# Patch statistics on ScalarE's accumulated outputs, and the value product as six passes of split halves

**Profiler page.** How to read it: one execution, slowest core, us unless ns; L and a number is a source line. 1 busy time by engine, 2 the same in 40 slices (tenths; PEclk the granted TensorE clock), 3 DMA queues, 4 the chain that set the end, 5 groups by cost and what they waited for, 6 DMA issues and landing times.

```text
span 633.0 us, 16239 instructions
## 1 busy us (share of the span) xinstructions
PE 600.7 (95%) x6184; PEld 540.8 (85%) x6184; DVE 549.9 (87%) x1104; ACT 392.7 (62%) x700; POOL 259.3 (41%) x448
## 2 busy tenths in 40 slices
PE   5699999999999999799679999999999999999997
PEld 3578888888888887689679999999999999999986
DVE  5888888888888888758699999999999999999993
ACT  3535454353544536545978878788777778877760
POOL 1575666666566675714122233233333232212220
PEclk9899999999999999889989999999999999999999
DMA  8871313113131201022345555565555654555550
GB/s 234 243 275 53 102 53 90 62 54 98 51 101 51 77 32 46 12 72 65 73 81 113 118 109 117 116 129 116 112 110 113 126 114 96 107 101 101 117 117 13
DMA packets 28521, 62.82 MB, mean 99 GB/s; under 512 B 3800, under 2 KB 14600, under 8 KB 27832
## 3 DMA queue, kind: packets, MB, share of 16 engines
q0 software_dynamic: 7776, 28.32, 23.8%
q1 hardware_dynamic: 19816, 33.49, 17.2%
q10 hardware_dynamic: 880, 0.36, 0.2%
HBM read 28.97 MB, written 4.85 MB: 53 GB/s over the span
## 4 chain that ended last, share of the span: by engine, by line
PE 83%; DVE 8%; ACT 5%; issue 2%; DMA 1%; POOL 1%; SPq 0%; POOLq 0%; DVEq 0%; ACTq 0%
PE ps_o L1552 9%; PE ps_s L1363 5%; PE ps_s L225 5%; PE ps_s L227 5%; PE ps_s L226 5%; PE ps_yl L1391 3%; PE ps_o L1452 3%; PE ps_x L1398 3%; PE ps_s L1541 3%; PE ps_s L1342 3%; PE ps_yl L225 3%; PE ps_o L1459 3%; PE ps_yl L226 3%; PE ps_o L1518 3%; PE ps_yl L227 3%; PE ps_o L1354 3%
## 5 line engine op out<-in xcount | busy, mean ns | idle before, releaser
L702 POOL DMA_DIRECT2D coef<-pair x36 | 31.1, 865 | 180.1 <-DVE pair L1001 137.1
L1256 ACT ACTIVATE epair<-pair,neg_lse 128x1024 f32<-128x1024 f32 x76 | 85.4, 1150 | 20.6 <-DVE coef L1001 15.2
L668 POOL TENSOR_TENSOR diag<-nident,mx 112x448 bf16<-112x448 f32 x88 | 85.0, 988 | 29.0 <-DVE mx L811 29.0
L988 DVE TENSOR_TENSOR pair<-sims 128x2048 f32<-128x2048 f32 x38 | 86.8, 2285 | 0.0
L1139 ACT ACTIVATE kT<-ps_x,bk 128x112 f32<-128x112 f32 x44 | 13.2, 350 | 97.9 <-PE ps_x L1398 97.9
L1552 PE MATMUL ps_o<-up,wT 128*128 128x256 f32 x288 | 65.3, 380 | 0.0
L1552 PEld LDWEIGHTS ps_o<-up,wT 128*128 128x128 f32 x288 | 53.4, 190 | 6.7 <-issue 0.2
L811 DVE TENSOR_REDUCE mx<-ps_s 112x4 f32<-112x448 f32 x88 | 50.0, 611 | 2.9 <-PE ps_s L1345 2.1
L1001 DVE SCALAR_TENSOR_TENSOR coef<-pair,best,epair 128x1024 f32<-128x1024 f32 x38 | 48.6, 1280 | 2.0 <-ACT epair L1256 1.0
L225 PE MATMUL ps_s<-hfT_hi,wu_lo 128*128 128x256 f32 (+1 forms) x160 | 48.0, 300 | 1.9 <-ACT upp L1228 1.5
L1001 DVE SCALAR_TENSOR_TENSOR pair<-pair,best,epair 128x1024 f32<-128x1024 f32 x38 | 48.7, 1281 | 0.0
(11 more groups left out here) (180 smaller groups left out, 1939.5 us busy)
## 6 DMA issues: line engine op xcount, KB each, us to landing
coef<-pair POOLq DMA_DIRECT2D x36, 512.0 KB, 5.1
coef<-coef POOLq DMA_DIRECT2D x18, 512.0 KB, 4.6
xT<-in_xT SPq DMA_DIRECT2D x22, 336.0 KB, 4.4
xin<-in_x SPq DMA_DIRECT2D x22, 336.0 KB, 4.7
hx<-h_dram SPq DMA_DIRECT2D x19, 128.0 KB, 2.2
hr<-h_dram SPq DMA_DIRECT2D x19, 128.0 KB, 2.0
h_dram<-h SPq DMA_DIRECT2D x21, 111.0 KB
out<-hr SPq DMA_DIRECT2D x18, 128.0 KB, 3.0
```

Source lines behind the costliest of these rows:

```text
L668: pool.tensor_tensor(diag[0:C, heads, :], nident[:, :].unsqueeze(1).to_broadcast([C, HB, C]), mx[:, heads].unsqueeze(2).to_broadcast([C, H ...
L988: dve.tensor_tensor(pair[:, heads, :, :], sims[:, t % 2, 0, heads, 0:XR].unsqueeze(3).to_broadcast([128, 2, XR, NK]), sims[:, t % 2, 1, he ...
L1256: act.activation(epair[:, n % 2, :, :], pair[:, n, :, :], ACT.Exp, bias=neg_lse[:, n:n + 1]).then_inc(q["epair_ready"], 1)
```

**Starting point.**

| what | value |
|---|---|
| time, median of 3 runs | 636.79 us (635.96 to 637.93) |
| profiled execution: time, span | 635.09 us, 633.0 us |
| PE, weight loads, DVE, ACT, POOL busy | 95%, 85%, 87%, 62%, 41% of the span |
| share of the chain that ended last | PE 83%, DVE 8%, ACT 5% |
| granted TensorE clock, mean | 0.989 |
| one round of the image loop, value product to value product | 190.58 to 201.76 us |

**Computes.**

```python
patches = patches.reshape(B, h * w, P * P * C)
y = _layernorm(patches, ln1_w, ln1_b)
y = jnp.einsum('bnp,pd->bnd', y, lin_w) + lin_b
y = _layernorm(y, ln2_w, ln2_b)
y = jnp.concatenate([cls, y], axis=1) + pos_embedding[:, :n + 1]
...
h = h + attn(_layernorm(h))      # q, k, v = x @ Wq.T + bq, x @ Wk.T + bk, x @ Wv.T + bv
h = h + ffn(_layernorm(h))       # gated MLP plus product-key experts
```

**Change tried.** The mean and the variance of the patches leave VectorE: ScalarE makes two passes over the 768 values with accumulated outputs, a scaled copy and a square, and GpSimd forms the reciprocal root as before. The value product takes its operands as high and low halves, six passes instead of two written products. ScalarE rounds the transposed rows to a high half (`hnT_hi`) beside the copy that the key and query products read; VectorE subtracts to give the low half (`hnT_lo`). The halves of the value weights are made once. The key product now stands ahead of the value product. The split of the similarity weights moves from the next-to-last rounds to the first round with attention. Semaphores and buffers follow; two of the waits on `st1_ready` in VectorE's loop go away.

```diff
 
         def copy_sims(act, t):
             act.wait_ge(q["sim_ps"], t + 1)
-            if t >= 2:
+            if t < 2:
+                act.wait_ge(var1_ready, NA)
+            else:
                 act.wait_ge(q["pair_ready"], 2 * (t - 1))
             act.activation(sims[:, t % 2, :, :, :].rearrange("p a b c -> p (a b c)"), ps_m[:, :],
                            ACT.Copy).then_inc(q["sims_ready"], 1)
...
             def _(sp):
                 def load_x(t, j, u):
                     if late(t, 2):
-                        sp.wait_ge(st1_ready, t - 1)
+                        sp.wait_ge(var1_ready, t - 1)
                     sp.dma_start(xin[:, u, :], I["x"][t, :, :]).then_inc(x_loaded[u], 16)
 
                 def load_xT(t, j, u):
...
                     pool.tensor_tensor(dst, ve[:, k, :], mhalf[0:C, :], ALU.pow).then_inc(done, 1)
 
                 def rstd_x(t, j, u):
-                    pool.wait_ge(mv1_ready, t + 1)
+                    pool.wait_ge(var1_ready, t + 1)
                     if late(t, 2):
                         pool.wait_ge(y_ready, t - 1)
-                    make_rstd(0, t, mv1[:, u, 1:2], rstd[:, 0, u:u + 1], rstd1_ready)
+                    make_rstd(0, t, var1[:, u, :], rstd[:, 0, u:u + 1], rstd1_ready)
                     if not late(t, NU):
+                        pool.tensor_tensor(mean[:, t:t + 1], nms1[:, u, :], minus_root[0:C, :],
+                                           ALU.mult).then_inc(mean_ready, 1)
                         pool.wait_ge(rstd1_ready, t + 1)
-                        pool.tensor_tensor(mr[:, t:t + 1], mv1[:, u, 0:1], rstd[:, 0, u:u + 1],
+                        pool.wait_ge(mean_ready, t + 1)
+                        pool.tensor_tensor(mr[:, t:t + 1], mean[:, t:t + 1], rstd[:, 0, u:u + 1],
                                            ALU.mult).then_inc(mr_ready, 1)
 
                 def rstd_y(t, j, u):
...
                     dve.wait_ge(hb_ready, t + 1)
                     if late(t, 2):
                         dve.wait_ge(h1_stored[u], 16 * j)
-                    if not isinstance(t, int):
-                        dve.wait_ge(st1_ready, t + 5)
                     dve.tensor_tensor(h1[:, u, :], ps_o[0:C, 0:D], hb[:, u, :], ALU.add).then_inc(h1_ready, 1)
-
-                def stats1(t, j, u):
-                    dve.wait_ge(x_loaded[u], 16 * (j + 1))
-                    dve.bn_stats(st1[:, u, 0:6], xin[:, u, 0:PD // 2])
-                    dve.bn_stats(st1[:, u, 6:12], xin[:, u, PD // 2:PD]).then_inc(st1_ready, 1)
 
                 def embed(t, j, u):
 
...
                                       bv[:, :].rearrange("p (h e d) -> p h e d", e=2, d=DK),
                                       ALU.add).then_inc(v_ready, 1)
 
+                def low_wv():
+                    dve.wait_ge(wv_hi_ready, 1)
+                    dve.tensor_tensor(wv_lo[:, :, :], wv[:, :, :], wv_hi[:, :, :],
+                                      ALU.subtract).then_inc(wv_lo_ready, 1)
+
+                def split_hn(t, j, u):
+
+                    dve.wait_ge(hnT_hi_ready, t + 1)
+                    if late(t, 1):
+                        dve.wait_ge(v_ps, t)
+                    dve.tensor_tensor(hnT_lo[:, :, :], ps_y[:, 0:KD * C].rearrange("p (k c) -> p k c", k=KD),
+                                      hnT_hi[:, :, :], ALU.subtract).then_inc(hnT_lo_ready, 1)
+
                 def low_simw():
 
                     dve.wait_ge(simw_hi_ready, 1)
...
                         split_xT(*tile_at(j, u, 3))
                     if has(0):
                         row_max(*tile_at(j, u, 0), 1, 4)
+                    if has(1) and not has(0):
+                        low_wv()
+                    if has(1):
+                        split_hn(*tile_at(j, u, 1))
                     if has(0) and not has(1):
                         split_hfT(dve, 0)
                     if has(-1):
...
                         values(*tile_at(j, u, 1))
                     if has(1) and not has(0):
                         low_centred()
-                    if has(3):
-                        stats1(*tile_at(j, u, 3))
                     if has(-1) and not has(0):
                         top_keys(dve, 0)
                         top_pairs(dve, 0)
...
                         for v in range(4):
                             aggregate_f(dve, v)
                         low_wide(0, down_lo, down, down_hi)
+                    if has(0) and not has(-1):
+                        low_simw()
                     if has(1) and not has(2):
-                        low_simw()
                         low_wide(1, wu_lo, wu, wu_hi)
                     if has(0) and not has(1):
                         low_wide(2, wg_lo, wg, wg_hi)
-                    if has(3):
-                        aggregate(st1_ready, mv1, st1, mv1_ready, t3, u3)
                     if has(3) and not has(2):
                         fold_bias()
                     if has(2) and not has(1):
...
                         act.wait_ge(lin_ps, t)
                     act.activation(xT_hi[:, :, :], xT[:, u, :, :], ACT.Copy).then_inc(xT_hi_ready, 1)
 
+                def patch_stats(t, j, u):
+
+                    act.wait_ge(x_loaded[u], 16 * (j + 1))
+                    if late(t, 2):
+                        act.wait_ge(rstd1_ready, t - 1)
+                        if not late(t, NU + 2):
+                            act.wait_ge(mr_ready, t - 1)
+                    if late(t, 1):
+                        act.wait_ge(var1_ready, t)
+                    spread = sims[0:C, :, :, :, :].rearrange("p a b c d -> p (a b c d)")[:, 0:PD]
+                    root = float(PD) ** -0.5
+                    act.activation(spread, xin[:, u, :], ACT.Copy, scale=-root / PD,
+                                   accum_out=nms1[:, u, :]).then_inc(nms1_ready, 1)
+                    act.wait_ge(nms1_ready, t + 1)
+                    act.activation(spread, xin[:, u, :], ACT.Square, bias=nms1[:, u, :], scale=root,
+                                   accum_out=var1[:, u, :]).then_inc(var1_ready, 1)
+
                 def round_weights():
                     for k in range(0, KP, KG):
                         act.wait_ge(fold_ready, k // KG + 1)
...
                     act.wait_ge(hnT_ps, t + 1)
                     act.activation(hnT[:, :, :], ps_y[:, 0:KD * C].rearrange("p (k c) -> p k c", k=KD),
                                    ACT.Copy).then_inc(hnT_ready, 1)
+                    if late(t, 1):
+                        act.wait_ge(v_ps, t)
+                    act.activation(hnT_hi[:, :, :], ps_y[:, 0:KD * C].rearrange("p (k c) -> p k c", k=KD),
+                                   ACT.Copy).then_inc(hnT_hi_ready, 1)
+
+                def round_wv():
+                    act.wait_ge(w_qkv, 16 * len(loads_qkv))
+                    act.activation(wv_hi[:, :, :], wv[:, :, :], ACT.Copy).then_inc(wv_hi_ready, 1)
 
                 def copy_k(t, j, u):
                     if not late(t, 1):
...
                             round_weights()
                             copy_rows()
                         if has(2) and not has(1):
+                            patch_stats(*tile_at(j, u, 3))
                             round_simw()
+                            round_wv()
+                        if not has(2):
+                            patch_stats(*tile_at(j, u, 3))
                     if has(1) and has(0):
                         copy_hnT(*tile_at(j, u, 1))
+                    if has(3) and has(1):
+                        patch_stats(*tile_at(j, u, 3))
                     if has(1):
                         copy_k(*tile_at(j, u, 1))
                     if has(0) and not has(1):
...
                                   start=False, stop=True).then_inc(st_ps, 1)
 
                 def project_v(t, j, u, late_y):
+                    pe.wait_ge(hnT_lo_ready, t + 1)
+                    if not late(t, 1):
+                        pe.wait_ge(wv_lo_ready, 1)
+                    pe.wait_ge(y_ready, late_y)
+                    for k in range(KD):
+                        pe.matmul(ps_l[0:C, 0:D], hnT_hi[:, k, :], wv_lo[:, k, :], start=k == 0, stop=False)
+                        pe.matmul(ps_l[0:C, 0:D], hnT_hi[:, k, :], wv_hi[:, k, :], start=False, stop=False)
+                        i = pe.matmul(ps_l[0:C, 0:D], hnT_lo[:, k, :], wv_hi[:, k, :], start=False, stop=k == KD - 1)
+                    i.then_inc(v_ps, 1)
+
+                def project_k(t, j, u):
+
                     pe.wait_ge(hnT_ready, t + 1)
                     if not late(t, 1):
                         pe.wait_ge(w_qkv, 16 * len(loads_qkv))
-                    pe.wait_ge(y_ready, late_y)
-                    for k in range(KD):
-                        i = pe.matmul(ps_l[0:C, 0:D], hnT[:, k, :], wv[:, k, :], start=k == 0, stop=k == KD - 1)
-                    i.then_inc(v_ps, 1)
-
-                def project_k(t, j, u):
-
                     for m in range(KD):
```

(31 more changed lines are left out.)

**Estimate beforehand.** TensorE was taken to bound the loop, with VectorE's chain nearly as long and bounding it after the change: some 0.3 us times about 20 rounds, 6 us, to 642.5 us; range 634 to 647.

**After the run.** Change in run time: +0.87%.

The changed kernel takes 642.4 us (641.8 to 643.33), against 636.95 us (635.96 to 637.93) before; the ratio is 1.0087, with a 95% interval of 1.0067 to 1.0107. It is slower by 5.45 us.

What follows compares the result with a forecast made beforehand.

Steps and rivals of the forecast that it cites:

- The second loop: Loop over 22 groups: patch product waits for VectorE's value copy, ending a chain from the row maximum; nearly TensorE's length.
- The first step that failed: Loop rounds: go from TensorE's bound, about 11.2 us, to VectorE's, some 0.3 us longer.
- TensorE's saving: Value product in six passes: 0.17 us a round; counts only if VectorE's slack absorbs the added operation, 633 us; faster 0.2.
- The statistics gave nothing back: Patch statistics taken from VectorE stand behind the value copy, where it waits for TensorE: no gain to the loop.
- The second step that failed: VectorE's chain: the added low-half operation lengthens a round by the 0.31 us such an operation holds the engine.
- no idle time shown: VectorE's chain from row maximum, 198.41 us, to value copy's end, 205.91: read as having no idle time in between.
- Start and end: Prologue and tail: move 1 or 2 us either way, as the value and similarity weights' splits change place.

**Why the prediction was right in its outcome and wrong in two steps.**

**The second loop was seen rightly.** The prediction said that TensorE's near-solid busy time hides a second loop: the patch product waits for VectorE's value copy, at the end of a chain that opens with the row maximum. The kernel went from 636.95 to 642.4 us, and 642.5 was predicted. The chain from row maximum to value copy grew from 7.50 to 7.81 us, a steady round from 11.14 to 11.46, and between 120 and 260 us the patch product's waits for the copy went from 1.0 us for weight loads to 3.9 us for weight loads and 3.0 us for matmuls. The 18 rounds from the second to the twentieth give 5.17 us in the profiled executions.

**The first step that failed: TensorE did not set the round before.** The prediction had a round go from TensorE's bound to VectorE's. But what a steady round has beyond its chain is 3.64 us before (11.14 - 7.50), 3.65 after (11.46 - 7.81), 3.66 after with the subtraction left out (11.15 - 7.49) and 3.66 after with GpSimd's fourth diagonal product halved (11.09 - 7.43): the chain set the round already. In the kernel before, the patch product's first weight load started 0.05 to 0.12 us after the end of the value copy in all fourteen rounds between 80 and 230 us, as it did after. One of these rounds:

```profile
183.23 0.39 DVE L880 TENSOR_TENSOR v_eo<-ps_yl,bv 112x256 f32<-112x256 f32 x1
183.67 0.17 PEld L1437 LDWEIGHTS ps_yl<-lin_lo,xT_hi 128*112 128x112 f32 x1 [0.19 <-DVE v_eo L880]
```

So all that the chain grew went into the steady round. TensorE's busy time, 190.00 of 190 us between 50 and 240 us, hid this. The second to the fourth round of before are another case, not set by the chain: they took 11.06 or 11.07 us with a chain of 7.25 to 7.27, and 3.80 or 3.81 us are left beyond it.

**TensorE's saving came to nothing in the steady rounds**, as forecast: with the added subtraction removed, and six passes kept, such a round took 11.15 us, as before the change. In the second to the fourth round, with a chain of 7.25 or 7.26 us, it showed: 10.95 us instead of 11.06 or 11.07. The Trainium skill's page "Perfetto Trace Analysis", section "Identifying the Most-Contended Engine", advises to optimise the engine with the highest occupancy first, and to judge TensorE's headroom by its weight loads and its share of peak arithmetic, not by matmul busy time. The trace agrees with leaving the matmuls' 95% of the span aside: weight loads were busy for 85% and VectorE for 87%, and what lengthened the round was the chain through VectorE and GpSimd.

**The statistics gave nothing back**, as forecast: with them alone moved to ScalarE the kernel took 637.26 us, a ratio of 0.9993 (0.9977 to 1.0008), and a round took 11.14 us. They stood behind the value copy, where VectorE waits for TensorE.

**The second step that failed is the price of the added operation.** The prediction took it as the 0.31 us for which an operation of that shape holds VectorE. That the round grew by about as much was chance. With the subtraction done twice the round stayed at 11.46 us and the kernel at 642.84. What the added operation costs is a lost place: VectorE's weighting of the embedding (yw) came 4.10 us after the row maximum, just ahead of GpSimd's fourth diagonal product of the round, and now it comes after 4.39 us, behind that product's start. These two lines are GpSimd's diagonal products in one round each, with count, nanoseconds min/median/max, and first and last start. Before:

```profile
L668 POOL TENSOR_TENSOR diag<-nident,mx x4: 932/932/1195, 199.1 to 202.6; 112x448 bf16<-112x448 f32 x4
```

After:

```profile
L685 POOL TENSOR_TENSOR diag<-nident,mx x4: 932/933/933, 183.6 to 187.0; 112x448 bf16<-112x448 f32 x4
```

Before, yw started at 202.51 us and the last product at 202.6; yw ran its 0.48 us, and the product was stretched from 932 to 1195 ns. After, the product started at 187.0 and yw at 187.27; the product ran its 933 ns and yw took 0.99. The main cause of the slowdown is thus that VectorE and GpSimd exclude each other here, and that the fourth diagonal product now goes first: then yw and the token sum behind it (h) both end after it, where before only h did. Up to the end of that product the chain now runs through GpSimd, which works without a gap from the first row maximum on:

```profile
183.59 1.82 POOL L685 TENSOR_TENSOR diag<-nident,mx 112x448 bf16<-112x448 f32 x2 [1.82 <-DVE mx L828]
185.37 0.19 POOL L637 TENSOR_TENSOR ve<-mv,eps 112x1 f32<-112x1 f32 x1
185.64 0.55 POOL L639 TENSOR_TENSOR rstd<-ve,mhalf 112x1 f32<-112x1 f32 x1
186.15 1.82 POOL L685 TENSOR_TENSOR diag<-nident,mx 112x448 bf16<-112x448 f32 x2
```

VectorE's own operations ahead of yw, the subtraction among them, no longer set the time. The sum: before, the product ended 5.36 us after the row maximum (203.77 - 198.41) and h 0.28 us after that; after, it ended 5.09 us after the row maximum (187.97 - 182.88), yw 0.29 us after that, and h's start 0.09 and its 0.48 us followed. That is 5.64 and 5.95 us, the 0.31 that the chain grew.

The proof is the run that left VectorE's work as it was: with the fourth product cut to half its heads, yw fell from 0.99 to 0.62 us and the round from 11.46 to 11.09, and the kernel took 635.8 us. And with the subtraction moved behind yw, and the value product behind the score shift, the chain lasted 7.48 us with all of the work in it; the kernel took 644.3 us all the same, since the score shift, the matmul that reads the diagonal products, then made TensorE wait 0.42 us for the fourth. The second subtraction was free for the same reason: it only shortened yw's wait, from 0.99 to 0.69 us.

The Trainium skill's page "SBUF — State Buffer", section "Who interferes with whom", has this as a rule: VectorE and GpSimd share a port pair as an exclusive lock; a VectorE instruction with two SBUF inputs contends for it with a GpSimd instruction that reads SBUF; and the order of issue decides which of the two blocks. The trace agrees, in both directions: 1195 ns instead of 932 for GpSimd where yw was first, 0.99 us instead of 0.48 for yw where the product was first. The recorded lengths are not simply laid end to end, though: the product grew by 0.26 us, where yw ran some 0.4 us beyond the product's start, and yw ended 0.29 us after the product, less than its own 0.48. The subtraction itself, with one input in PSUM, took 0.38 us wherever it stood, beside a diagonal product too. The prediction counted all the time up to the value copy as VectorE's work, with no idle time shown; but before the change h took 0.98 us there, where yw ahead of it, of the same shape, took 0.48, and that was the sign of a wait.

**Start and end** were forecast at 1 or 2 us either way. In the profiled executions the second round began 3.37 us later and the last two rounds gave 1.42 us back. The granted clock between 20 and 50 us was 0.94 before and 0.81 after. That a late second round makes a longer kernel is not shown: with the statistics alone moved, the profiled execution began it 4.30 us later than before, and the median time was the same (637.26 us, against 637.57). How much of the 5.45 us is the start's was not settled. Nor was why the kernel with the value product alone changed, with the same rounds of 11.46 us, took 639.3 us; its executions at a mean granted clock of 0.979 took 642.86 and 643.07 us, those at 0.989 took 637.8 to 640.12.

**What to carry to other kernels.**

Before an operation is added to an engine's chain, ask not only how long it is but what it pushes past: here a second 0.3 us were free, as a wait followed, and the first had cost yw its turn ahead of GpSimd. Two operations of the same shape with durations of 0.48 and 0.98 us in one trace were a wait without a semaphore; look at what GpSimd does at such a moment, and count its instruction into the chain. To find what sets a round, subtract the chain's length from the round's in several variants: where the rest stays the same (here 3.64 to 3.66 us), the chain sets it, however busy another engine looks. A saving on that other engine is worth nothing then, here 0 in the steady rounds.

**What the hardware showed that was not expected.**

The exclusion leaves a sharp mark: in every kernel the first of the two two-input operations to come behind the fourth diagonal product ended 0.27 to 0.29 us after the product's recorded end in the steady rounds (203.77 and 204.05 before; 187.97 and 188.26 after; 194.50 and 194.79 with the product halved), however early it had started in these kernels. ScalarE's two passes with accumulated outputs, 0.85 and 0.94 us over 768 values, each bring a read of the accumulator of 0.20 and 0.19 us; they fitted into time in which ScalarE had waited for the key product, and the statistics moved alone left the round at 11.14 us.
